# One score pair per step for the first batch, and a turned-score lag of 11 steps in place of 13

## The diff under test

T_LAG goes from 13 to 11, and with it SH and TAIL and all that counts from them. A new function score_pair gives batch 0 one pair of scores in each of the steps 0 to 5, and the pairs of batches 1 to 3 two steps sooner than before. A new function turn_at places the turning of batch 0's maxima at steps 3 and 6 and of the others at 5 and 11; VectorE's copy follows one step later, ScalarE's transfer two. The first projections of batches 2 and 3 (EARLY) come three steps later. Fixed step numbers of the tail are lowered by two. The projection of a batch's values goes from its step 5 to its step 7.

```diff
--- before.py
+++ after.py
@@ -51,10 +51,10 @@
 UW = 12
 N_P, N_PT = 4, 3
 N_E = 4
-T_LAG = 13
+T_LAG = 11
 SH = T_LAG + 2
 TAIL = SH - 2
-EARLY = (0, 3, 15, 27)
+EARLY = (0, 3, 18, 30)
 KQ, KT = 3 * HD, 3 * HD + 1
 
 
@@ -359,6 +359,10 @@
         S_KINDS = [(half, kind) for half in range(2) for kind in ("first", 0, 1)]
         T_KINDS = [(half, kind) for half in range(2) for kind in (0, 1, "quad")]
 
+        def turn_at(b, half):
+
+            return (3, 6)[half] if b == 0 else 6 * half + 5
+
         def heads_of(kind):
 
             return range(4) if kind in ("first", "quad") else range(2 * kind, 2 * kind + 2)
@@ -388,7 +392,7 @@
         WIDE_READY = 89 + TAIL
         STEPS_END = {0: WIDE_FROM + 34 if stop > 3 else WIDE_READY, 4: (B - 1) * UN + 23 + SH}
         FRONT_STEPS, FRONT_FROM = 21, 10
-        KEYS_AT = tuple(64 + 6 * b for b in range(B))
+        KEYS_AT = tuple(62 + 6 * b for b in range(B))
         LAST_AT = {0: 50 + TAIL, 4: 20 + SH}
 
         def tasks(sub, s):
@@ -412,6 +416,13 @@
             if 0 <= s < B * UN and s % 2 == 0:
                 return s // UN, s % UN // 2
             return None
+
+        def score_pair(sub, s):
+
+            if 0 <= s < PAIRS:
+                return 0, s
+            at = pair(sub, s + 2)
+            return at if at is not None and at[0] > 0 else None
 
         def f_unit(o, at):
 
@@ -617,8 +628,8 @@
 
             def fill_tail(sub, s):
 
-                if sub == 0 and 64 <= s < WIDE_FROM:
-                    if s == 64:
+                if sub == 0 and 62 <= s < WIDE_FROM:
+                    if s == 62:
                         pe.wait_ge(n_out.sem, n_out.done(2 * B - 1))
                     times = 0 if any(f_unit(o - TAIL, 41) is not None for b, o in tasks(sub, s)) else 2
                 elif sub == 4 and 0 <= s < T_LAG:
@@ -792,6 +803,10 @@
                 a.then_inc(e_gu.sem, 1)
 
             def background(sub, s):
+                for b, o in tasks(sub, s):
+                    for half in range(2):
+                        if o == turn_at(b, half):
+                            turn_max(sub, b, half)
                 for b, o in early(sub, s):
                     if o == -11:
                         pe.wait_ge(ld[f"xb{b}"], 16)
@@ -809,11 +824,9 @@
                 if sub == 0 and stop > 4 and s in KEYS_AT:
                     project(4, KEYS_AT.index(s), "k")
                 for b, o in tasks(sub, s):
-                    if o == 5:
+                    if o == 7:
                         project_values(sub, b)
                     for half in range(2):
-                        if o == 6 * half + 7:
-                            turn_max(sub, b, half)
                         if o == T_LAG + 6 * half + 9:
                             turn_out(sub, b, half)
                     if o == SH + 15:
@@ -849,7 +862,7 @@
 
             def stream(sub, start):
                 for s in range(start, STEPS_END[sub]):
-                    at = pair(sub, s)
+                    at = score_pair(sub, s)
                     if at is not None:
                         if sub == 0 and s == 0:
                             pe.wait_ge(consts, 10)
@@ -1094,7 +1107,7 @@
                         store_keys(4, b, 1, k4_out)
                     for b, o in tasks(sub, s):
                         for half in range(2):
-                            if o == 6 * half - 5 and b >= 2:
+                            if o == 6 * half - 7 and b >= 2:
                                 load_stacks(sub, b, half)
 
             def load_group_qk(g):
@@ -1291,8 +1304,8 @@
                             pool.tensor_tensor(frs[:, :], fve[:, :], mhalf[:, 0:2], ALU.pow).then_inc(f_rstd, 1)
                         if o == 46:
                             ln_root(2, b)
-                if sub == 0 and stop > 3 and 54 <= s < 59:
-                    low_piece(W_PIECES[s - 54], s - 54, w_hi, w_lo)
+                if sub == 0 and stop > 3 and 52 <= s < 57:
+                    low_piece(W_PIECES[s - 52], s - 52, w_hi, w_lo)
                 if sub == 4 and stop > 5 and s in (16, 22, 28, 34):
                     k = (s - 16) // 6
                     if k % 2 == 0:
@@ -1508,6 +1521,10 @@
                 act.activation(hid[:, q % 4, 0, :], pr[:, q % 2, :], ACT.Copy).then_inc(e_hi.sem, 1)
 
             def background(sub, s):
+                for b, o in tasks(sub, s):
+                    for half in range(2):
+                        if o == turn_at(b, half) + 2:
+                            load_max(sub, b, half)
                 for b, o in early(sub, s):
                     if o == -9:
                         queries_or_keys(sub, b, "k")
@@ -1520,8 +1537,6 @@
                     second_keys(KEYS_AT.index(s - 1))
                 for b, o in tasks(sub, s):
                     for half in range(2):
-                        if o == 6 * half + 9:
-                            load_max(sub, b, half)
                         if o == T_LAG + 6 * half + 8:
                             copy_out(sub, b, half)
                     if o == SH + 16:
@@ -1543,16 +1558,16 @@
                     silu_half(0, 0)
                 if sub == 4 and stop > 5 and s == 57 + SH:
                     hidden_high(0, 0)
-                if sub == 0 and stop > 2 and 30 <= s < 36:
-                    sign_weights(s - 30)
-                if sub == 0 and stop > 3 and 53 <= s < 58:
-                    if s == 53:
+                if sub == 0 and stop > 2 and 28 <= s < 34:
+                    sign_weights(s - 28)
+                if sub == 0 and stop > 3 and 51 <= s < 56:
+                    if s == 51:
                         act.wait_ge(ld["wqk"], 32)
                         for w in range(2):
                             act.wait_ge(q_out[w], 32 * (B // 2))
                             act.wait_ge(k_out[w], 32 * (B // 2))
-                    high_piece(W_PIECES[s - 53], w_hi)
-                if sub == 0 and stop > 3 and s == 60:
+                    high_piece(W_PIECES[s - 51], w_hi)
+                if sub == 0 and stop > 3 and s == 58:
                     act.wait_ge(ld["w"], 16)
                     bias_tables(0)
 
@@ -1896,6 +1911,10 @@
                 dve.tensor_tensor(hid[:, q % 4, 1, :], pr[:, q % 2, :], hid[:, q % 4, 0, :], ALU.subtract).then_inc(e_lo.sem, 1)
 
             def background(sub, s):
+                for b, o in tasks(sub, s):
+                    for half in range(2):
+                        if o == turn_at(b, half) + 1:
+                            copy_max(sub, b, half)
                 for b, o in early(sub, s):
                     if o == -10:
                         copy_xT(b, "xT", sub, b)
@@ -1905,11 +1924,9 @@
                     if o == 5:
                         copy_xT(b, "xT", sub, b)
                 for b, o in tasks(sub, s):
-                    if o == 6:
+                    if o == 8:
                         values(sub, b)
                     for half in range(2):
-                        if o == 6 * half + 8:
-                            copy_max(sub, b, half)
                         if o == T_LAG + 6 * half + 10:
                             divide_out(sub, b, half)
                     o -= SH
```

## The computation

```python
# L0_attn: 16 heads of 16
scores = jnp.einsum('bhqd,bhkd->bhqk', q, k) * hd ** (-0.5)
scores = jnp.where(causal, -jnp.inf, scores)
attn = jax.nn.softmax(scores, axis=-1)
out = jnp.einsum('bhqk,bhkd->bhqd', attn, v)
# the whole
x = _layernorm(x + _L0_attn_ref(...)); x = _layernorm(x + _L0_xattn_ref(...)); x = _layernorm(x + _L0_ffn_ref(...))
x = _layernorm(x + _L1_attn_ref(...)); x = _layernorm(x + _L1_xattn_ref(...)); x = _layernorm(x + _L1_ffn_ref(...))
```

## Baseline

| | |
|---|---|
| time, median of 3 runs | 762.7 us (760.43 to 764.65) |
| the profiled execution: its own time | 767.29 us |
| the profiled execution: span in the profile | 765.4 us |
| mean granted clock of TensorE | 0.968 |
| TensorE products, busy | 689.3 us (90%) |
| VectorE, busy | 436.0 us (57%) |
| ScalarE, busy | 280.3 us (37%) |
| GpSimd, busy | 190.9 us (25%) |
| DMA | 46.23 MB, mean 60 GB/s |

### One profiled run, no edit

How to read it: one execution, slowest core, us unless ns; L and a number is a source line. 1 busy time by engine, 2 the same in 40 slices (tenths; PEclk the granted TensorE clock), 3 DMA queues, 4 the chain that set the end, 5 groups by cost and what they waited for, 6 DMA issues and landing times. The chain is left out here.

```text
span 765.4 us, 13118 instructions
## 1 busy us (share of the span) xinstructions
PE 689.3 (90%) x4626; PEld 538.3 (70%) x4626; DVE 436.0 (57%) x951; ACT 280.3 (37%) x639; POOL 190.9 (25%) x226
## 2 busy tenths in 40 slices
PE   8789987888999999998999998889888999999992
PEld 6346664565676888887898797645555788888882
DVE  1233477668763545564555466345662377777777
ACT  4013553965615451371362252204344422222220
POOL 4011011212311431350241142230011124334421
PEclk9888998999999999999999999999998999999997
DMA  6995820001220001010020020553320001211201
GB/s 195 196 306 156 209 43 1 2 2 42 83 76 1 29 11 36 14 34 27 1 79 0 0 43 1 125 166 68 77 66 2 1 22 41 62 41 41 56 5 55
DMA packets 36750, 46.23 MB, mean 60 GB/s; under 512 B 4192, under 2 KB 28640, under 8 KB 36704
## 3 DMA queue, kind: packets, MB, share of 16 engines
q1 hardware_dynamic: 36192, 45.49, 22.1%
q10 hardware_dynamic: 512, 0.13, 0.1%
HBM read 31.78 MB, written 13.63 MB: 59 GB/s over the span
## 5 line engine op out<-in xcount | busy, mean ns | idle before, releaser
L1670 DVE TENSOR_REDUCE nmx<-pS 128x4 f32<-128x1024 f32 (+1 forms) x48 | 58.8, 1224 | 95.6 <-PE pS L537 95.6
L1380 ACT ACTIVATE pbuf<-pTO 128x1024 f32<-128x1024 f32 x48 | 49.1, 1023 | 106.6 <-PE pTO L557 106.6
L1217 POOL TENSOR_TENSOR pbuf<-pbuf,rinv 128x512 f32<-128x512 f32 x48 | 49.9, 1040 | 149.3 <-DVE rinv L1713 149.3
L1370 ACT ACTIVATE pbuf<-pS,nmax 128x128 f32<-128x128 f32 (+1 forms) x128 | 52.3, 417 | 91.7 <-DVE nmax L1707 91.5
L1223 POOL TENSOR_TENSOR rstd<-veps,mhalf 128x2 f32<-128x2 f32 x24 | 17.2, 718 | 193.7 <-DVE veps L1735 193.7
L1503 ACT ACTIVATE sg<-pS 128x512 f32<-128x512 f32 x34 | 20.3, 597 | 103.9 <-PE pTO L790 52.7
L988 PEld LDWEIGHTS pG<-wr,hid 128*128 128x128 f32 x408 | 53.3, 191 | 5.0 <-issue 2.5
L988 PE MATMUL pG<-wr,hid 128*128 128x256 f32 x408 | 54.4, 283 | 2.2 <-DVE X L2073 2.2
L2073 DVE SCALAR_TENSOR_TENSOR X<-pG,cwe,X 128x256 f32<-128x256 f32 x136 | 56.2, 476 | 0.0
L940 PE MATMUL pG<-stk,qr 128*128 128x512 f32 x192 | 51.5, 407 | 2.2 <-DVE X L1995 2.2
L790 PE MATMUL pS<-XTr,wr 128*128 128x512 f32 x204 | 53.4, 397 | 0.0
(11 more groups left out here) (206 smaller groups left out, 1446.5 us busy)
## 6 DMA issues: line engine op xcount, KB each, us to landing
stk<-qk_stacks SPq DMA_DIRECT2D x64, 192.0 KB, 4.4
wqkv<-in_wexp SPq DMA_DIRECT2D x17, 384.0 KB, 3.1
qk_stacks<-kr SPq DMA_DIRECT2D x8, 512.0 KB, 3.1
qk_stacks<-qr SPq DMA_DIRECT2D x8, 512.0 KB, 5.3
ww<-in_wwide SPq DMA_DIRECT2D x8, 512.0 KB, 3.7
qk_stacks<-kr SPq DMA_DIRECT2D x8, 256.0 KB, 2.2
qk_stacks<-qr SPq DMA_DIRECT2D x8, 256.0 KB, 3.8
X<-in_x SPq DMA_DIRECT2D x4, 256.0 KB, 2.9
```

What stands on the lines that cost most here:

```text
L1217: pool.tensor_tensor(v, v, rinv[:, u % N_P, 0:n].unsqueeze(2).broadcast_to(list(v.shape)), ALU.mult).then_inc(normed.sem, 1)
L1370: e = act.activation(dst[:, h, :], src[:, h, :], ACT.Exp, bias=nmax[:, u % N_P, h:h + 1], accum_out=rsum[:, u % N_P, h:h + 1])
L1380: act.activation(pexp[:, n % N_E, :, :], pTT[:, :, :], ACT.Exp).then_inc(n_exp.sem, 1)
L1670: dve.reduce_max(dst, pSS[:, :, :].rearrange("p e (h k) -> p e h k", h=4 if kind == "first" else 2), AX.X, negate=True).then_inc(n_max.sem, 1)
```

## A guess before measuring

TensorE was taken to set the pace at the front of the first small-head attention, broken by one transfer wait. Terms -2.4 - 3 - 3.5 + 4 = -4.9 us gave 758.0 us, range 752.5 to 763.5.

## Measured

The kernel now needs 2.1% more time.

The changed kernel takes 779.8 us (median of 4 runs, 776.77 to 786.24) against 763.67 us for the kernel before (4 runs, 760.43 to 776.84). The ratio is 1.0211, 95% interval 1.0154 to 1.0269: slower by about 16 us. Each ratio in this document is taken over runs in the faster of the two states that a kernel shows, and so is not exactly the quotient of the medians beside it. In the changed kernel's profiled execution (776.77 us, span 775.0) the mean granted clock is 0.960, against 0.968 in a span of 765.4 before.

What follows compares the result with a forecast made beforehand.

Steps and rivals of the forecast that it cites:

- The transfer of the first batch's maxima: Front of the first small-head attention: issued about four steps earlier, it should land before the turned scores, saving 2.4 us.
- The clock at the front: First small-head attention, 50 to 70 us: if TensorE stays busy, much of the clock loss goes, an estimated 3 us saved.
- Sixteen filling products fewer: Both small attentions: twelve filling products dropped at the starts and four at the ends, saving about 3.5 us.
- waits between the first batch's pairs: Both small attentions: five score pairs in each wait up to 0.6 us for banks still being read, adding 4 us.
- The rest moves as a block, with work per step unchanged: Everything behind the fronts: shifts together with the same work per step, given no term in the sum.
- The way to end slower that was named: Both small-attention fronts: gaps between score pairs lower TensorE's clock, 6 us gaps plus 4 us clock, 767 us; slower 0.10.

## Review

### Why the prediction was wrong

**The main cause.** The change puts ScalarE's requests for the transfers of the score maxima ahead of its copy of the finished attention outputs in the same step. The copy then starts up to 1.36 us late, TensorE's waits for it grow from 7.9 to 13.6 us, and in or just behind four of these waits the granted clock falls to its lower level of 1.2 GHz. With only the requests moved back behind the copy the changed kernel took 760.04 us, ratio 0.9947 (0.9898 to 0.9996), where the change as made has 1.0211. With only the requests moved ahead of the copy in the kernel before, it took 799.92 us, ratio 1.0419.

**How much of it is clock.** Clock short of full is the span times one less the mean granted clock. Between the changed kernel and the one with the order undone the profiled spans differ by 18.0 us. Of these 15.9 are clock short of full (31.0 less 15.1) and 2.1 the rest. Four half-speed stretches of the changed trace begin within a wait for the copy or less than 2 us behind one, and make 17.2 us of its 31.0: the clock is 0.57 in 77 to 89 us, 0.53 in 108 to 119, 0.57 in 545 to 553 and 0.57 in 569 to 577. With the order undone none begins at such a wait. There 108 to 112 us have 0.57 (1.7 us), behind a wait for VectorE, and 500 to 620 us have 1.00. When the late copies were left and only TensorE's idle ahead of them was filled with products that nobody uses, the ratio fell from 1.0211 to 1.0048, and in the kernel before with the order exchanged from 1.0419 to 1.0101. So the gap as idle time is the small part, and the clock that falls with it the large one. Two falls of the changed trace can be read at their gaps. TensorE, start, us, and idle before:

```profile
79.00 1.11 PE L602 MATMUL pG<-ident,ou 128*128 128x128 f32 x4 [1.51 <-ACT ou L1410]
```

These products already took 1.11 us, where they take 0.66 at the full clock: the clock had fallen within the idle. It is 1.00 in 77.0 to 77.5 us, 0.80 in 77.5 to 78.0 and 0.50 from 78.0 on, and TensorE's last product ahead of the gap had ended at 77.49. The next 10 us, 80 to 90, have a clock of 0.60, where the same stretch had 1.00 before. The second, at 544 us:

```profile
543.91 0.66 PE L602 MATMUL pG<-ident,ou 128*128 128x128 f32 x4 [1.38 <-ACT ou L1410]
...
545.55 1.03 PE L542 MATMUL pS<-tri,identb 128*128 128x512 bf16 x2
```

Soon behind it a pair of products of 512 columns took 1.03 us (at 545.55), where one had taken 0.60 at 536.00, and 540 to 550 us have 0.77 where before had 1.00. Four of the eleven waits for the copy came with a fall, and one of 1.14 us at 533 us did not. What tells them apart is left open.

In the Trainium skill, "TensorE: Matmul & The Clock Gate", the section "A second HAM failure mode: psum-queue depth-cycling" describes micro-idles between groups of products that make the clock go back and forth between its two levels. This case's traces agree: 31.0 and 51.1 us of clock short of full with gaps of up to 2.1 us in place, 12.9 and 17.7 with the same gaps filled. The Trainium skill's "PSUM — Partial Sum Buffer", section "Engine vs sequencer instructions", calls ScalarE's queue strictly first in, first out. The trace agrees: the copy, whose input had been complete since 530.0 us (the end of the weighted values), began at 533.73, behind the exponential of 531.66 and the two transfer requests that stand ahead of it in the program. For a request behind a copy the order is looser: in the kernel before, one began at 530.05 us, while the copy that stands ahead of it in the program began at 530.28.

**Point by point.**

- The transfer of the first batch's maxima, asked for four steps earlier, should have landed when the turned scores need it, and save 2.4 us of idle: right. The first turned scores start at 49.21 us with no idle before them, and the time from the first scores to them fell from 27.6 us (24.09 to 51.64) to 25.2 (24.02 to 49.21), by 2.4 us in all, fewer filling products and new waits between pairs of scores included.
- The clock at the front, 3 us saved: right in kind. In the two traces the stretches from 50 to 70 us went from clocks of 0.56 and 0.76 to 1.00 and 0.83, which is 5.1 us less short of full. But these are one execution each, and the traced one of the kernel before is short by 24.5 us where others of it are short by only 15.9. Over the executions recorded together, the kernel before and the changed one with the order undone reach about the same least clock short, 15.9 and 14.3 us. How much of the 3 us was really there stays open.
- Sixteen filling products fewer saved 3.5 us, waits between the first batch's pairs added 4: about right together. The products went from 158 to 142. In the second small attention the same distance went from 22.2 us (496.06 to 518.24) to 22.5 (498.84 to 521.31). The waits themselves, 0.47 to 0.66 us at several pairs and their turnings, are in the trace. TensorE's waits for the maxima rose from 3.4 to 5.3 us in the pairs' line, and 1.1 and 0.7 us came in at two lines that had none: 3.7 us more.
- "The rest moves as a block, with work per step unchanged", a term put at nothing: this is the step that failed. It cost 18.0 us of profiled span, the difference between the changed kernel and the one with the order undone. The work of a step is the same, its order on ScalarE isn't. The diff moves load_max to the head of the step, and with a batch of 12 steps the transfer of one batch falls into the step of the copy of the batch before it, both in the kernel before (9 steps into the batch, against 21 of the one before) and after (7 against 19). It was to be read from the diff alone.
- The way to end slower that was named, gaps between the pairs of scores that lower the clock at the start of both small-head attentions, to 767 us: the mechanism was the right one, its place wrong. Where the pairs stand closely (30 to 40 and 499 to 516 us) no fall of the clock followed. The gaps that mattered were behind the front, at the copy of the outputs, and the kernel took 779.8 us.

Without the exchanged order the measured ratio is 0.9947, and the forecast of 758.0 us (4.9 less than before) is one of 0.994. The interval of the measured ratio reaches from 0.990 to just under 1, and that the two lie so close is in part luck. The terms outside the clock were forecast at 1.9 us less in sum; over ten executions with the order undone the span times the clock is 739.8 us on the mean, against 742.6 in the thirteen of the kernel before beside them, 2.8 less. Of a gain of 4 us (0.53% of some 764) that leaves about 1 us for the clock, an estimate, where 3 had been counted.

### What to carry to other kernels

When a diff moves an instruction within its step, write down for each engine what else falls into that step, from other batches too, and in what order it is now issued: here two transfer requests ahead of a copy of another batch cost 2.7% (1.0211 against 0.9947). On an engine whose compute somebody waits for, place transfer requests behind that compute when both fall due together. Where TensorE is the pace, price a gap of a microsecond by the clock that follows it and not by its length: growth of waits by 5.7 us came with a loss of 16 us, and four useless products of 0.26 us ahead of each such wait gave back most of it. Read the clock in more than one execution of each kernel before giving a part of a difference to it.

### What the runs showed of the hardware

Two things I had not expected. First, a request for a transfer holds ScalarE's later work back: two of them took 1.29 us in its queue, and the copy behind them started 1.05 us after the engine came free. Where the copy comes first in the program, as in the kernel before, a request is made while the engine is still at work (530.05 us, ahead of the copy's start at 530.28) and costs the copy nothing. Second, in the same program the clock differs from run to run, and the time with it: the changed kernel's four runs had spans of 775.0, 775.8, 779.2 and 784.4 us at clocks of 0.960, 0.958, 0.952 and 0.945. The product of the two stays within 744.0 and 741.3 us, so that the spread between runs is nearly all clock. How many gaps a kernel has does not tell how far its executions spread: the kernel with the most waiting for the copy (17.6 us) ran from 797.91 to 802.70 us in four, and the kernel before, with 7.9 us, from 760.75 to 776.38 in nineteen.
